# Three steps of a layer norm spread over tiles 0, 1 and 2 of the quantised attention stage

## What was changed

In the block loop of `attn2_vector`, the statistics of the next block move from after tile 1 to after tile 0, and the reciprocal root from after tile 2 to after tile 1. Applying them, and the query integers, stay after tile 2. The work and the number of operations are the same.

```diff
                     second(b, t)
-                    if t == 1:
-                        normalise(link, (b + 1) % BLOCKS, step=0)
-                    elif t == 2:
-                        normalise(link, (b + 1) % BLOCKS, step=1)
-                        normalise(link, (b + 1) % BLOCKS, step=2)
-                        if not last:
-                            query_ints(b + 1)
+                    if t < 3:
+                        normalise(link, (b + 1) % BLOCKS, step=t)
+                    if t == 2 and not last:
+                        query_ints(b + 1)
                 dve.wait_ge(o2_ready, BT * b + BT)
```

## The program it belongs to

```python
def _layernorm(x, axis=-1, eps=1e-05):
    m = jnp.mean(x, axis=axis, keepdims=True)
    v = jnp.var(x, axis=axis, keepdims=True)
    return (x - m) / jnp.sqrt(v + eps)

x = x + jnp.tanh(g_xattn[2]) * _L2_xattn_ref(_layernorm(x, axis=-1), ctx_2048, mask_BxSxS2_ff0, ...)

def _L2_xattn_ref(x, cond, mask, wq, bq, wk, bk, wv, bv, wo, bo):   # 16 heads of 16 channels
    q = _w8a8_linear(x, wq, bq)          # x and wq rounded to integers of +-127 by row
    k = cond @ wk.T + bk
    v = cond @ wv.T + bv
    scores = jnp.einsum('bhnd,bhld->bhnl', q, k) * inv_sqrt_d + mask[:, None]
    attn = jax.nn.softmax(scores, axis=-1)
    o = jnp.einsum('bhnl,bhld->bhnd', attn, v)
    return _w8a8_linear(o, wo, bo)
```

## The kernel as it stood

| what | value |
|---|---|
| time, median of 3 runs | 1570.24 us (1568.06 to 1575.88) |
| the profiled execution | 1568.06 us, span 1566.3 us, mean granted clock 0.932 |
| PE busy | 1262.2 us (81%) |
| DVE busy | 963.5 us (62%) |
| ACT busy | 497.3 us (32%) |
| POOL busy | 326.1 us (21%) |
| L1480 DVE, scaled scores, x32 | busy 20.6 us, idle before it 18.3 us, of which 17.4 us for PE L1317 |
| L1487 DVE, maximum subtracted, x16 | first start 725.7 us, last start 887.3 us |

### Its profile

How to read it: one execution, slowest core, us unless ns; L and a number is a source line. 1 busy time by engine, 2 the same in 40 slices (tenths; PEclk the granted TensorE clock), 3 DMA queues, 4 the chain that set the end, 5 groups by cost and what they waited for, 6 DMA issues and landing times.

```text
span 1566.3 us, 19834 instructions
## 1 busy us (share of the span) xinstructions
PE 1262.2 (81%) x6710; PEld 707.3 (45%) x6718; DVE 963.5 (62%) x2359; ACT 497.3 (32%) x684; POOL 326.1 (21%) x334
## 2 busy tenths in 40 slices
PE   0127999999979999977778757647898989999997
PEld 0114444444434446654456423333454445455654
DVE  8995454545353435666888879936888788722222
ACT  3363121212101323323232234522454445531110
POOL 1121000000014330005433434443333333000000
PEclk9999999999979999988988878866999999999999
DMA  9100000002000020010111000013232222000001
GB/s 317 44 14 1 0 0 0 0 0 98 0 20 1 1 68 1 0 27 1 27 27 27 1 23 1 1 31 102 82 91 77 81 81 88 26 0 0 0 0 54
DMA packets 68857, 55.34 MB, mean 35 GB/s; under 512 B 25396, under 2 KB 62132, under 8 KB 68532
## 3 DMA queue, kind: packets, MB, share of 16 engines
q1 hardware_dynamic: 68148, 54.22, 11.5%
q10 hardware_dynamic: 640, 0.26, 0.1%
HBM read 39.45 MB, written 14.68 MB: 35 GB/s over the span
## 4 chain that ended last, share of the span: by engine, by line
PE 60%; issue 17%; DVE 14%; POOL 7%; ACT 1%; DMA 1%; DVEq 0%; SPq 0%; POOLq 0%; ACTq 0%
PE banks L1020 7%; PE banks L2154 7%; PE banks L420 6%; PE banks L637 6%; PE banks L416 5%; POOL sb_work L1460 4%; PE banks L853 4%; PE banks L1027 4%; PE banks L845 3%; PE banks L427 3%; PE banks L431 3%; PE banks L2119 2%; DVE sb_work L2391 1%; PE banks L2104 1%; PE banks L2140 1%
## 5 line engine op out<-in xcount | busy, mean ns | idle before, releaser
L2391 DVE TENSOR_REDUCE sb_work<-banks 128x2 f32<-128x512 f32 x256 | 164.7, 686 | 47.0 <-PE banks L2119 44.6
L2263 ACT ACTIVATE sb_work<-banks 128x1024 f32<-128x1024 f32 x128 | 131.0, 1024 | 126.6 <-PE banks L2140 126.5
L537 DVE TENSOR_TENSOR sb_work<-sb_work,banks 128x512 f32<-128x512 f32 x72 | 49.4, 686 | 125.9 <-ACT sb_work L504 125.9
L1460 POOL TENSOR_TENSOR sb_work<-sb_work,sb_consts 128x512 f32<-128x512 f32 x64 | 68.6, 1104 | 237.6 <-ACT sb_work L1404 222.5
L1020 PE MATMUL banks<-sb_work,sb_shelf 128*128 128x512 f32 x256 | 114.4, 592 | 0.0
L504 ACT ACTIVATE sb_work<-banks 128x512 f32<-128x512 f32 x72 | 42.9, 596 | 181.5 <-PE banks L416 116.2
L420 PE MATMUL banks<-sb_work,sb_shelf 128*128 128x512 f32 (+1 forms) x192 | 92.1, 629 | 8.6 <-DVE sb_work L580 8.6
L996 POOL TENSOR_TENSOR sb_late<-sb_w2n 128x1024 f32<-128x1024 f32 x10 | 22.7, 2268 | 364.2 <-DVE sb_work L691 363.6
L637 PE MATMUL banks<-sb_work,sb_ctx_nat 128*64 128x512 f32 (+15 forms) x512 | 90.9, 514 | 7.8 <-DVE sb_work L699 7.8
L1099 DVE TENSOR_TENSOR sb_work<-sb_work,banks 128x512 f32<-128x512 f32 x32 | 22.0, 688 | 112.8 <-ACT sb_work L1085 112.8
L416 PE MATMUL banks<-sb_work,sb_shelf 128*128 128x512 f32 (+1 forms) x192 | 84.9, 593 | 0.0
(11 more groups left out here) (296 smaller groups left out, 2481.9 us busy)
## 6 DMA issues: line engine op xcount, KB each, us to landing
sb_work<-scratch SPq DMA_DIRECT2D x64, 192.0 KB
scratch<-sb_work SPq DMA_DIRECT2D x32, 192.0 KB, 2.1
sb_work<-ctx_t SPq DMA_DIRECT2D x16, 256.0 KB, 4.3
scratch<-sb_work SPq DMA_DIRECT2D x32, 128.0 KB, 2.1
sb_work<-ctx_t SPq DMA_DIRECT2D x4, 512.0 KB, 3.5
sb_ctx_nat<-ctx SPq DMA_DIRECT2D x1, 2048.0 KB, 10.6
sb_raw<-wguT SPq DMA_DIRECT2D x1, 2048.0 KB, 15.0
scratch<-sb_work SPq DMA_DIRECT2D x32, 64.0 KB, 1.8
```

The costliest lines, as they stand in the source:

```text
L1460: ins = nc.gpsimd.tensor_tensor(km_[:, hf, k, :, :], keys.unsqueeze(1).broadcast_to([P, 8, SEQ]), hm2.unsqueeze(2).broadcast_to([P, 8, SEQ ...
L2263: nc.scalar.activation(pt3[:, h % 2, :, :], o, ACT.Exp).then_inc(exp3, 1)
L2391: nc.vector.tensor_reduce(out=mx3[:, tc, k, 2 * hp:2 * hp + 2], in_=bank[u % 2].rearrange("p (h s) -> p h s", h=2), axis=AX, op=ALU.max).t ...
```

## Forecast, written ahead of the run

The start of tile 3's shifted scores was taken to bound each block; 0.6 to 0.9 us later in each of four blocks made about 3 us, so 1573.3 us, range 1568 to 1579 us, within 0.5%: 0.86.

## Measured

New time over old: 1.0086, so slower.

| | median | lowest to highest | runs |
|---|---|---|---|
| before | 1570.38 us | 1568.06 to 1575.88 us | 7 |
| after | 1587.24 us | 1580.99 to 1587.82 us | 7 |

The change makes the kernel slower: the ratio of after to before is 1.0086, with a 95% interval from 1.0067 to 1.0105, which is 13.5 us of 1571. The two medians lie further apart, 16.9 us: the ratio takes in three more runs of after, and the runs of after lie in two groups, 1581 to 1584 us and 1587 to 1588 us. The profiled execution of after took 1582.68 us, its span is 1580.9 us, 14.6 us longer than the span before.

The account below looks back on a forecast made before the run.

Parts of the forecast that it names:

- The block is ruled by when tile 3 gets its shifted scores: Attention blocks: a serial chain from tile 3's shifted scores (789.97) to ACT's key copy, which waited 8.61 us for PE.
- The statistics take 2.54 us of DVE's queue in the new place, as in the old: DVE's queue: the statistics, 2.54 us with their last wait, leave the place ahead of tile 3 for that ahead of tile 2.
- 1.54 us of them are hidden: Ahead of tile 2, DVE idles 1.54 us for PE's scores; 1.00 us of the statistics is not hidden.
- The root's 2.17 us, leaving the place after tile 2, hardly helps: After tile 2: DVE free 2.17 us sooner, less tile 3's delay; hardly on the path, product taken up 1.23 us late.
- A longer gap ahead of tile 3 may cost PE granted clock: PE ahead of tile 3: lower clock costs a further microsecond or two a block, giving about 1579 us.
- The strongest way to the other side: Block's end: DVE's quantising, not PE's keys, ends it; gains about 0.5 us a block, 2 us in all, 1568.2 us.
- the order as forecast: DVE's new order: tile 3 starts 0.6 to 0.9 us later a block, about 3 us over four blocks.

## Review

### Why the prediction was wrong

The prediction was 1573.3 us, no change beyond 0.5%, with a range up to 1579 us; the kernel took 1587.24 us, by the ratio 0.86% longer than before (0.67 to 1.05%). Its steps, with the rows of before that the second one needed:

```profile
775.72 9.04 POOL L1460 TENSOR_TENSOR sb_work<-sb_work,sb_consts 128x512 f32<-128x512 f32 x8
777.06 1.79 DVE L1487 TENSOR_TENSOR sb_work<-sb_work 128x1024 f32<-128x1024 f32 x1
792.55 1.22 DVE L1487 TENSOR_TENSOR sb_work<-sb_work 128x1024 f32<-128x1024 f32 x1
...
913.16 2.11 DVE L148 TENSOR_SCALAR sb_mv<-sb_mv 128x4 f32<-128x4 f32 x1
913.22 2.03 POOL L2064 MEMSET sb_shelf<- 128x2304 f32 x1
```

- **The block is ruled by when tile 3 gets its shifted scores, through ACT, PE's product and PE's next keys to the key copy.** Right. The stage grew by 14.5 us: 15.1 us more came ahead of tile 3's scaled scores, and only 0.7 us came back behind them. Not all of it was due to DVE's order: 2.6 us came ahead of the end of tile 0's division, where no part of the change lies. ACT's key copy still waited for PE (8.82 us against 8.61 us).
- **The statistics take 2.54 us of DVE's queue in the new place, as in the old.** Wrong, and this step sank the forecast. They were put at 2.54 us and took 4.95 us with their last wait (781.52 to 786.47). I carried a duration measured while POOL was silent to a moment when POOL was spreading tile 3's keys. The rows of before had what was needed: POOL ran that work from 775.72 to 784.76 us, across DVE's idle gap ahead of tile 2 (up to 782.05 us), so the gap that looked free was free only on DVE. The same trace also showed the price: the subtraction of the maximum (L1487, 128x1024, twice from SBUF) took 1.79 us beside POOL and 1.22 us alone, and one of the very operations that were moved, L148, took 2.11 us instead of 0.17 us in the next stage, beside a POOL operation of 2.03 us.
- **1.54 us of them are hidden, so 1.00 us is added ahead of tile 2, and with the root in the statistics' old place 0.6 to 0.9 us ahead of tile 3.** The order part was right: taking the longer statistics out, tile 3 is 3.0 us late in four blocks, 0.75 us a block. The whole delay was 3.17 us in each of the first three blocks and 2.98 us in the last.
- **The root's 2.17 us, leaving the place after tile 2, hardly helps.** Right. With the root alone moved ahead of tile 3 the kernel lost 13.3 us (9.4 to 17.1), more than the 4 x 2.17 = 8.7 us of delay.
- **A longer gap ahead of tile 3 may cost PE granted clock.** This was the third way named, about 1579 us. Longer rows of PE are part of the outcome, but what they cost isn't settled. In the third block after, PE's products for tile 1's values took 2.97 us instead of 1.89 us, and the fourth block's mean granted clock fell from 0.80 to 0.74. Yet the same products took 2.63 us in one block of the kernel before with only POOL's keys of tile 3 made small, and 2.67 and 2.94 us in two blocks of a kernel whose stage was 5.1 us shorter than before, so a late tile 3 isn't needed for it. A delay of about 0.8 us a block (3.2 to 3.8 us in the four) cost 5.2 us where nothing collided, both with POOL's keys of tile 3 shrunk and with the short operations put after tile 1. Each 5.2 us is known to some 3 us, so about 2 us on top of the delay is less than these runs resolve.
- **The strongest way to the other side, DVE's quantising ending the block, 1568.2 us.** It didn't occur: after the change the keys ended each of the three blocks that make keys, in the first by 0.36 us (760.26 against 759.90 us). In the first block of before the quantising had ended 1.44 us behind the keys (760.58 against 759.14 us), so the way was near at hand there.

The main cause of the measured loss is the collision of DVE's short operations with POOL. With the same order and POOL's keys of tile 3 cut to 1 of 64 columns, the change cost 5.2 us instead of 13.5 us; with all work kept and only the four BATCH_NORM_STATS2 left beside POOL, it cost 5.2 us as well. So 8.3 us is the collision (good to some 4 us), about 3 us is the order as forecast, and the remaining 2 us is within the noise; no run isolated PE's lower clock.

The Trainium skill, page "SBUF — State Buffer", section "Who interferes with whom", states the mechanism: VectorE and GpSimd share one pair of SBUF ports, a VectorE operation in a two-port mode contends with GpSimd, one with two SBUF inputs contends with a GpSimd operation that reads SBUF, and the one that comes second waits for the whole operation of the other. This case's trace agrees: L145 and L147 have two inputs in SBUF, L148 is a TENSOR_SCALAR from SBUF to SBUF, POOL's key spreading reads SBUF, and each of the three took 0.92 to 1.01 us instead of 0.16 to 0.17 us and ended within 0.03 us of the end of a POOL operation of 1.04 us. In which mode L148 ran no trace shows. It also agrees for L1129, four TENSOR_SCALAR, with 3.23 us instead of 1.14 us.

Why the change as a whole (tile 3 late by 3.17 us a block) cost no more than the root alone (2.17 us a block) is read from the rows and was not tested further. With the root alone PE had one gap of 4.41 us ahead of tile 3 in the second block, and transposes (1.97 us) and product (3.23 us) ran at a granted clock of 0.50, the level of 1.2 GHz, as they did before behind a gap of 2.23 us. With the whole change PE had, in the same block, a gap of 2.16 us ahead of tile 2 and one of 1.49 us ahead of tile 3; the slow transposes (1.59 us) fell on tile 2, and those of tile 3 took 1.09 us and the product 2.71 us. The first block looked otherwise (one gap of 3.17 us ahead of tile 3, its transposes 1.97 us), so this reading covers the second block only. The costs of the parts don't add up: the 8.3 us of the collision is what it costs within the whole change.

### What to carry to other kernels

An idle gap on VectorE is free for a piece of work only if GpSimd is silent in it, or if the work doesn't wait for GpSimd: look at POOL's row over the same microseconds before carrying a duration there. Work of many short dependent operations is at most risk: here three operations of 0.17 us lost about 0.8 us each, while the subtraction over 128x1024 elements lost 0.57 us. Splitting such a block of work by what collides (here BATCH_NORM_STATS2 beside POOL, the short operations later) turned 13.5 us lost into 5.2 us lost; with the root left in its old place as well it became 2.7 us won.

### What the runs showed of the hardware that was not expected

- A VectorE operation on 128x4 elements took 0.92 to 1.01 us beside running GpSimd operations of 1.04 us, against 0.16 to 0.17 us alone, and three on the way to the last result each paid it anew: each ended with a GpSimd operation, and GpSimd's next one was running before the following one got through. L146, of the same form and between the first two, took 0.15 us. In the kernel before, in the next stage, three that don't wait for each other (L148 to L150) shared one wait: they took 2.11, 2.04 and 1.97 us and ended together with a GpSimd MEMSET of 2.03 us.
- BATCH_NORM_STATS2 did not wait for GpSimd: four took 1.40 us alone and 1.39 us beside POOL's key spreading.
- A delay on PE's path can cost more than itself: with the root alone moved, 2.17 us ahead of tile 3 became 2.94 us in the second block, as PE's keys then took 6.13 us instead of 5.36 us, at a mean granted clock of 0.59 instead of 0.68. It can also cost less: with the whole change 3.17 us became 2.47 us in that block.
